# Search, turns and copies of a four-layer transformer kernel in a new order on each engine

### What does this kernel compute?

```python
# layer 1, shifted windows, 16 heads of 8
qkv = jnp.roll(h @ w_qkv + b_qkv, -SHIFT, axis=1).reshape(B, nw, WIN, 3, H, D)
...
# layer 1, top-16 cross-attention
scores = jnp.einsum('bqhd,bkhd->bhqk', q, k) / jnp.sqrt(jnp.float32(D)).astype(h.dtype)
top_s, top_i = jax.lax.top_k(scores, TOPK)          # TOPK = 16 of 77
attn = jax.nn.softmax(top_s, axis=-1)
...
# layer 3; anchor is the condition, the same for every position
combined = jnp.concatenate([nx, evidence, anchor], axis=-1)
router_logits = combined @ router_W + router_b
router_probs = jax.nn.softmax(router_logits, axis=-1)
h = jax.nn.silu(jnp.einsum('btc,ecr->bter', combined, e_w1) + e_b1)
expert_out = jnp.einsum('bter,erh->bteh', h, e_w2) + e_b2
routed = jnp.sum(expert_out * router_probs[..., None], axis=-2)
g = jax.nn.sigmoid(jax.nn.silu(combined @ gate_w1 + gate_b1) @ gate_w2 + gate_b2)
return x + g * (routed @ out_w + out_b)
```

### Which lines change?

In the search, `replace_first` of a group follows its `first_8` at once, groups 0 and 1; the last two steps of group 3 are done in two halves. ScalarE does two groups' exponentials first and the copies of the turned weights between them. GpSimd selects group 1 ahead of the gates of layer 2. TensorE has 14 idle products in this phase and no waits on steps of the search before them; it had 35. In the window phase it gets five after the scores and two after the first transposes. In the rotary phase the masked banks are opened while VectorE works on the keys, and ScalarE masks half of the keys. The experts' products with the condition become seven columns (`HB`), made ahead of the last MLP in place of six idle products and used as bias. The last norm's modulation and the copy of x go from ScalarE to VectorE. Layer 0's condition columns are made in two parts and those of layer 1 are spread otherwise.

```diff
             def window_attention(p):
...
                 scores(p)
+                idle(5, BQ)
                 pe.wait_ge(wexp_done.sem, wexp_done.count(p, 1))
                 transposes(p, 0)
+                idle(2, BK)
...
             def top_attention(p):
...
-                for c in (0, 1):
-                    pe.wait_ge(left_a_ready.sem, left_a_ready.count(p, c + 1))
-                    idle(5, BQ)
+                idle(4, BQ)
                 pe.wait_ge(kept["proto_kv_kept"], 1)
                 experts_out(BK, 4, 2 * NE).then_inc(made["e2o_b_made"], 1)
-                for step in (top_b, left_b_ready):
-                    for c in (0, 1):
-                        pe.wait_ge(step.sem, step.count(p, c + 1))
-                        idle(5, BQ)
                 pe.wait_ge(sel_ready.sem, sel_ready.count(p, 1))
                 transposes(p, 0)
-                for step in (left_a_ready, top_b):
-                    pe.wait_ge(step.sem, step.count(p, 3))
-                    idle(5, 0)
+                idle(3, 0)
                 pe.wait_ge(kept["e2o_b_kept"], 1)
+                pe.wait_ge(pt_ready[0].sem, pt_ready[0].count(p))
+                values(p, 0, start=True)
                 pe.wait_ge(sel_ready.sem, sel_ready.count(p, 2))
                 transposes(p, 1)
-                pe.wait_ge(pt_ready[0].sem, pt_ready[0].count(p))
-                values(p, 0, start=True)
+                idle(4, 1)
                 pe.wait_ge(pt_ready[1].sem, pt_ready[1].count(p))
                 values(p, 1)
-                pe.wait_ge(left_b_ready.sem, left_b_ready.count(p, 3))
-                idle(5, 1)
+                idle(3, 1)
...
                 last_transposes(p, 0)
-                last_transposes(p, 1)
                 pe.wait_ge(pt_ready[2].sem, pt_ready[2].count(p))
                 values(p, 2, stop=True)
+                pe.wait_ge(sel_last.sem, sel_last.count(p, 3))
+                last_transposes(p, 1)
...
             def top_16(p):
-                for pair in ((0, 1), (2, 3)):
-                    for step in (first_8, replace_first, next_8, replace_next):
-                        for c in pair:
-                            step(p, c)
...
+                for c in (0, 1):
+                    first_8(p, c)
+                    replace_first(p, c)
+                for step in (next_8, replace_next):
+                    for c in (0, 1):
+                        step(p, c)
+                for step in (first_8, replace_first, next_8):
+                    for c in (2, 3):
+                        step(p, c)
+                replace_next(p, 2)
+                select(p, 2, 3)
+                for half in range(2):
+                    j0 = half * CH // 2
+                    replace_next(p, 3, j0, j0 + CH // 2)
+                    select(p, 3, 4 + half, j0, j0 + CH // 2)
...
                 if kind == TOP:                      # ScalarE
+                    top_exps(p, 0)
+                    top_exps(p, 1)
                     keep_cond2()
-                    top_exps(p, 0)
                     keep_kv2()
-                    top_exps(p, 1)
                     keep_e2o_a()
+                    copy_pt(p, 0)
                     keep_e2o_b()
                     top_exps(p, 2)
-                    copy_pt(p, 0)
+                    copy_pt(p, 1)
                     top_exps(p, 3)
-                    copy_pt(p, 1)
...
                     select(p, 0)                     # GpSimd
+                    select(p, 1)
                     gates(2)
-                    select(p, 1)
...
             def turned_scores(p):
...
-                if kind == ROPE:
-                    for c in range(1, NCH):
...
-                        pe.matmul(bank(BST[c], 0, CH * P), self_mask_b[:, :],
-                                  ident_b[:, :].unsqueeze(1).broadcast_to([P, CH, P]), start=True, stop=False,
-                                  skip_group_check=True)
...
+            def rope_keys(p):                        # ScalarE; VectorE masks the first half only
+
+                act.wait_ge(rope_sum.sem, rope_sum.count(p))
+                for j in (2, 3):
+                    ins = act.activation(KM[:, j, :], k_roped[:, :], ACT.Copy, scale=heads[:, j:j + 1])
+                ins.then_inc(km_ready[1].sem, 1)
...
                 if p == 8:                           # weights_for
-                    idle(6, BXT)
+                    for j in range(NHB):
+                        ins = pe.matmul(bank(BQ, j * WIDE, (j + 1) * WIDE), w(3, "hidden", (3 * j + 2) * P),
+                                        cond.broadcast_to([P, WIDE]), start=True, stop=True)
+                    ins.then_inc(made["hidden3_made"], 1)
...
             def open_experts():
...
-                for j in range(4):
-                    hidden_part(j, 2, j == 3, False)
...
-                hidden_part(NHB - 1, 2, False, False)
-                pe.wait_ge(kept["e2o_a_kept"], 1)
-                hidden_part(5, 2, True, False)
...
             def proto():                             # ScalarE
-                act.activation(XC[:, :], bank(BX, X_AT, NX), ACT.Copy).then_inc(ready["x_copied"], 1)
-                modulate(PROTO_AT)
                 preload(ACT.Exp, PROTO_AT - 1)
...
             def proto():                             # VectorE
+                dve.wait_ge(var_ready.sem, var_ready.count(PROTO_AT))
+                dve.tensor_copy(XC[:, :], bank(BX, X_AT, NX)).then_inc(ready["x_copied"], 1)
+                dve.wait_ge(xnT_done.sem, xnT_done.count(PROTO_AT))
+                dve.tensor_scalar(HT[:, :], bank(BXT, XT_AT, XT_AT + P), vcol(3, "gamma"), vcol(3, "beta"), ALU.mult,
+                                  ALU.add).then_inc(h_ready.sem, 1)
```

More of the change, by code:

```diff
@@ L158, in build @@
         cols_raw = sb("cols_raw", [P, 9])
+        HB = sb("HB", [P, NHB])
         stats = sb("stats", [P, 6])
@@ L266, in build @@
         q_ready = event("q_ready", HEADS)
-        km_ready = event("km_ready", OWN_KV, 2)
+        km_ready = [event(f"km_ready{half}", OWN_KV) for half in range(2)]
         v_ready = event("v_ready", OWN_KV)
@@ L507, in norm @@
                 act.wait_ge(rstd_done.sem, rstd_done.count(p))
+                if p == PROTO_AT:
+                    act.wait_ge(ready["x_copied"], 1)
                 act.activation(XN[:, :], bank(BX, X_AT, X_AT + P), ACT.Copy, scale=rstd[:, 0:1]).then_inc(xn_ready.sem, 1)
@@ L511, in modulate @@
                 l = LAYER[p]
-                if l < 3 and p != 1:
+                if p != 1:
                     act.wait_ge(kept["ada0_kept" if p == 0 else f"cols{l}_kept"], 1)
@@ L519, in modulate @@
                 at = 2 * (p - 3 * l)
-                shift, scale = (vcol(3, "beta"), vcol(3, "gamma")) if l == 3 else (
-                    AG[:, l, at:at + 1], AG[:, l, at + 1:at + 2])
-                act.activation(HT[:, :], src, ACT.Identity, bias=shift, scale=scale).then_inc(h_ready.sem, 1)
+                act.activation(HT[:, :], src, ACT.Identity, bias=AG[:, l, at:at + 1],
+                               scale=AG[:, l, at + 1:at + 2]).then_inc(h_ready.sem, 1)
             def copy_q(p):
@@ L649, in experts @@
                         act.wait_ge(router_step, 2)
-                    act.activation(HE[:, j, :], hidden_block(j), ACT.Silu,
-                                   bias=vcol(3, "hidden", j)).then_inc(hidden_ready, 1)
+                    if j == 0:
+                        act.wait_ge(kept["hidden3_kept"], 1)
+                    act.activation(HE[:, j, :], hidden_block(j), ACT.Silu, bias=HB[:, j:j + 1]).then_inc(hidden_ready, 1)
                     if j == 1:
@@ L669, in _ @@
                     copy_v(p)
+                if kind == ROPE:
+                    rope_keys(p)
                 if kind in TURNED:
@@ L855, in scores @@
                     if kind in OWN_KV:
-                        pe.wait_ge(km_ready.sem, km_ready.count(p, i + 1))
+                        pe.wait_ge(km_ready[i].sem, km_ready[i].count(p))
                     for c in range(first, NCH):
@@ L955, in project_out @@
                 if more_cols:
-                    cols(1, "ada", 4, 6, 3)
+                    cols(1, "ada", 2, 4, 3)
                 else:
@@ L989, in turned_attention @@
                     pe.wait_ge(loaded["w0_mid"], 16)
-                    cols(0, "ada_ff", 0, 4, 7).then_inc(made["cols0_made"], 1)
+                    cols(0, "ada_ff", 2, 4, BX).then_inc(made["gates0_made"], 1)
                 subtract_maxima(p, 1)
-                pe.wait_ge(exp_done.sem, exp_done.count(p))
-                transposes(p, 0)
-                subtract_maxima(p, 2)
+                if p == 0:
+                    subtract_maxima(p, 2)
+                    pe.wait_ge(exp_done.sem, exp_done.count(p))
+                    transposes(p, 0)
+                else:
+                    pe.wait_ge(exp_done.sem, exp_done.count(p))
+                    transposes(p, 0)
+                    subtract_maxima(p, 2)
```

(93 more changed lines are left out.)

43 lines of the change are left out of this document (21 added, 22 removed).

### Where does the old version spend its time?

One profiled execution on the slowest core, in us unless ns is written; L12 is line 12 of the kernel. 1 busy time (PEld: TensorE's weight loads), 2 busy tenths in 40 slices (PEclk: granted clock), 3 DMA queues, 4 the chain that ended last, 5 costly groups with the idle time before them and its releaser, 6 DMA issues.

```text
span 127.2 us, 2433 instructions; the slowest of 8 cores (123.2 to 127.2 us)
## 1 busy us (share of the span) xinstructions
PE 113.4 (89%) x932; PEld 81.0 (64%) x940; DVE 53.9 (42%) x244; ACT 59.0 (46%) x175; POOL 18.2 (14%) x44
## 2 busy tenths in 40 slices
PE   7989998997984899899999899898899899998890
PEld 2459866795841666498455476755587487398790
DVE  6529652523157322299950111444752263000263
ACT  4535322863487203237243363446262359445860
POOL 6700110005120001016800001011000100102000
PEclk9999999999999657975699999999999999999999
DMA  3799999960000000000000000000000000000000
GB/s 94 131 284 317 310 349 310 341 237 5 0 3 0 5 0 0 0 0 5 0 0 0 3 0 0 5 0 0 0 0 5 0 0 0 5 3 0 0 0 21
DMA packets 1883, 7.74 MB, mean 61 GB/s; under 512 B 464, under 2 KB 1232, under 8 KB 1488
## 3 DMA queue, kind: packets, MB, share of 16 engines
q1 hardware_dynamic: 1728, 7.53, 19.1%
q10 hardware_dynamic: 144, 0.07, 0.2%
HBM read 7.53 MB, written 0.07 MB: 60 GB/s over the span
## 4 chain that ended last, share of the span: by engine, by line
PE 67%; issue 12%; ACT 11%; DVE 4%; POOL 3%; ACTq 0%; DVEq 0%; POOLq 0%
PE PS L713 18%; PE PS L717 6%; PE PS L941 3%; PE PS L893 3%; POOL rstd L420 3%; PE PS L865 3%; PE PS L730 3%; ACT HT L522 3%; PE PS L1135 3%; PE PS L902 3%; PE PS L923 3%; PE PS L1149 2%; PE PS L804 2%; PE PS L753 2%; ACT square L505 2%
## 5 line engine op out<-in xcount | busy, mean ns | idle before, releaser
L713 PE MATMUL PS<-zero_b 128*128 128x512 bf16 x103 | 31.2, 426 | 1.7 <-POOL zero_b L409 0.9
L713 PEld LDWEIGHTS PS<-zero_b 128*128 128x128 bf16 x111 | 12.2, 112 | 11.4 <-issue 5.3
L420 POOL TENSOR_TENSOR rstd<-var_eps,minus_half 128x1 f32<-128x1 f32 x10 | 5.6, 557 | 78.0 <-ACT square L505 77.9
L1360 DVE TENSOR_REDUCE MX<-PS 128x4 f32<-128x512 f32 (+2 forms) x20 | 9.7, 545 | 7.3 <-PE PS L865 6.7
L500 ACT ACT_TABLE_LOAD x8 | 10.3, 1283 | 0.1
L557 ACT ACTIVATE E<-PS,MX 128x128 f32<-128x128 f32 (+2 forms) x24 | 6.0, 341 | 8.1 <-DVE MX L1360 8.1
L902 PE MATMUL PS<-FIRST,E 128*77 128x128 f32 (+1 forms) x34 | 5.6, 280 | 2.0 <-ACT E L557 1.8
L600 ACT ACTIVATE ONT<-PS 128x128 f32<-128x128 f32 x6 | 1.7, 277 | 11.4 <-PE PS L953 11.4
L893 PE MATMUL PS<-FIRST,MX 128*128 128x128 f32 (+1 forms) x48 | 6.7, 275 | 0.1
L902 PEld LDWEIGHTS PS<-FIRST,E 128*77 128x77 f32 (+1 forms) x34 | 3.9, 144 | 3.6 <-ACT E L557 2.7
L508 ACT ACTIVATE XN<-PS,rstd 128x128 f32<-128x128 f32 x9 | 3.3, 367 | 6.0 <-POOL rstd L420 6.0
(11 more groups left out here) (274 smaller groups left out, 238.0 us busy)
## 6 DMA issues: line engine op xcount, KB each, us to landing
W<-in_w SPq DMA_DIRECT2D x1, 2052.5 KB, 24.0
W<-in_w SPq DMA_DIRECT2D x1, 1920.0 KB, 14.0
W<-in_w SPq DMA_DIRECT2D x1, 1600.0 KB, 18.9
W<-in_w SPq DMA_DIRECT2D x1, 768.0 KB, 7.7
W<-in_w SPq DMA_DIRECT2D x1, 320.0 KB, 6.5
W<-in_w SPq DMA_DIRECT2D x1, 192.0 KB, 5.2
W<-in_w SPq DMA_DIRECT2D x1, 128.0 KB, 3.8
TABLES<-in_tables SPq DMA_DIRECT2D x1, 128.0 KB, 13.8
```

The lines of the kernel that those rows point to most:

```text
L420: pool.tensor_tensor(rstd[:, :], var_eps[:, :], minus_half[:, :], ALU.pow).then_inc(rstd_done.sem, 1)
L713: pe.matmul(bank(at, 0, 512), zero_b[:, :].broadcast_to([P, P]), zero_b[:, :].broadcast_to([P, 512]), start=True, stop=True)
L1360: dve.tensor_reduce(MX[:, c, :], bank(c, 0, CH * n).rearrange("p (h k) -> p h k", h=CH), AX.X, ALU.max, negate=True).then_inc(max_done.sem, 1)
```

### What were the times without the change?

| what | before |
|---|---|
| median of 3 runs, us | 128.62 (128.56 to 128.78) |
| the profiled execution's own time, us | 129.03 |
| its span on the slowest core (core 2), us | 127.2 |
| spans of the eight cores, us | 123.2 to 127.2 |
| mean granted TensorE clock of the cores | 0.946 to 0.973 |
| busy, share of the span: TensorE / VectorE / ScalarE / GpSimd | 89% / 42% / 46% / 14% |
| idle products (L713) on core 2 | 103, 31.2 us |
| chain of waits: TensorE / issue / ScalarE / VectorE / GpSimd | 67% / 12% / 11% / 4% / 3% |

### Did it help?

Change in run time: -7.9%.

The changed kernel takes 118.38 us (median of 4 runs, 118.30 to 118.46) where the kernel before took 128.66 us in the same session (128.56 to 128.78): a ratio of 0.9213, 95% interval 0.9171 to 0.9255. The profiled execution took 118.46 us with a span of 116.7 us on its slowest core, which is core 0 (before: 129.03 us, and 127.2 us on core 2).

What follows compares the result with a forecast made beforehand. TensorE was taken to set the end in most of the span, with idle products ahead of ready work in the top-16 stage. Terms of 5.5, 1.5, 1.6, 0.8 and 0.2 us sum to 9.6 us: 119.0 us, range 116.3 to 122.0.

Steps and rivals of the forecast that it cites:

- The top-16 search: Top-16 stage: 14 idle products instead of 35, earlier exponentials and selections; group 2's transposes about 6 us earlier, counted 5.5 us.
- The clock in the shifted phase: Shifted window phase: seven idle products in gaps waiting for exponentials hold the clock; 2 us, counted at 1.5.
- The tail: End of kernel: condition products become bias columns, table load starts beside the last norm's modulation; 1.6 us.
- The rotary phase: Rotary phase: three mask products of 0.76 us leave the chain, half the key masking goes to ScalarE; 0.8 us.
- The first phases: First phases of the kernel: said to give 0.2 us, with no mechanism named.
- The way to the other side: Search, tail, next MLP: 21 fewer products leave the clock at half, ten more us, 129.5 us; chance of slower 0.04.

### Why was the prediction right, and where its steps were off?

The kernel went from 128.66 to 118.38 us; 119.0 us was forecast, with 116.3 to 122.0 as the range. The forecast was a sum of five terms worth 9.6 us. The spans of the slowest cores differ by 10.5 us, and the terms measured so:

**The top-16 search, counted at 5.5 us: held in size and main cause.** The reading was that TensorE's idle products stood ahead of work that was ready, that they held up a copy on ScalarE, and that the copy held up the exponential for the last selection. At full clock the phase went from 26.17 to 20.37 us, 5.80 us, and between the two slowest cores from 29.46 to 23.15. This is the main cause of the measured gain: with the 35 idle products put back in the changed kernel, and nothing else changed, it took 125.58 us, 7.2 us more. With TensorE's new list alone in the kernel before, it took 123.06 us (121.29 to 123.27), 5.5 us less than the 128.51 us beside it, and the phase 21.95 us at full clock; the new order on the other three engines is worth another 1.58 us, but only then. With the old products in front the phase took 27.03 us at full clock, 0.86 us more than before, of which TensorE's own new order of values and transposes explains 0.7 us. The prediction counted these as one gain and didn't see that the second hangs on the first. Its second half, the late last selection, was not on the path in the kernel before: the selection ended 2.9 us before the transposes that read it, which stood behind idle products and the transposes of group 2.

**The clock in the shifted phase, counted at 1.5 us: right mechanism, too small for the phase, near the mark in the time.** The step took half of 6 us of products at half clock, 3 us, made it 2 us for waits for copies and counted 1.5. On the cores whose clock had fallen the two phases up to the next norm went from 20.09 to 17.47 us, 2.6 us. With only these seven products added, the kernel before took 126.77 us and the clock stayed at full speed there on all cores. In the profiled executions without them (the kernel before and two variants) the clock fell there on 13 of 24 cores, in those with them (the changed kernel and four variants) on 0 of 40. The subtraction was the mis-sized part: 2.6 us of the 3 came back in the phase. In the time of the slowest core less of it arrives, since other cores, with the clock up there before or with a fall in the search, come to set the end: the seven products alone won 1.7 us by the medians (126.77 against 128.51 us; ratio 0.9895, 0.9801 to 0.9990), and taking them out of the changed kernel gave 119.74 us, 1.4 us more, with runs from 118.53 to 121.10.

**The tail, counted at 1.6 us: held in size.** The step made the experts' products with the condition a bias and let a table load run beside the last norm's modulation. From the last norm to the end the slowest cores went from 12.98 to 11.49 us, 1.49 us. The table load started 0.01 us behind the scaled copy of x on ScalarE, and the modulation ran beside it on VectorE in 0.42 us of the chain. Up to the modulation 0.95 us are won, from there to the exponentials 0.75, and behind them 0.2 us are lost. This was read from the two traces and not tried by itself.

**The rotary phase, counted at 0.8 us: wrong.** The step took three mask products (0.76 us) and half of the key masking off the chain because they were in it. The phase went from 13.65 to 13.62 us, and with this part put back the changed kernel took 118.34 us, the same as with it. A second chain ran beside the one shown: four maxima of the scores on VectorE, 2.48 us, which the next products read. When the masks left their place, a wait for a maximum filled it, so that only 0.28 us were won behind the start of the scores, and in their new place the masks delayed that start by 0.25 us. What the chain of waits shows is the path that ended last, not how far the next one is behind.

**The first phases, counted at 0.2 us:** the first cross-attention gave 0.45 us on every core, by a cause that no run separates. What the self-attention phase gave or cost is lost in its scatter of over 1 us between cores.

**The way to the other side, 129.5 us:** it said that with 21 products fewer the clock falls in the search and stays low through the next MLP. The fall exists: with none of the fourteen left, all eight cores fell, six of them first at 58 to 63 us, where no core of the changed kernel falls, and the kernel took 120.17 us. The slowest core was at half clock for 17 us and its search took 24.84 us, against 20.37 at full clock. But the clock was back before the next norm, and the MLP took 5.84 us against 5.83. With the fourteen, six cores fell, for 3.6 to 7.0 us each, and all were back by 60.3 us. The seven products of the window phase held the clock there on all cores. The 129.5 us don't come out of the step's own terms either: ten us on top of 119.0 are 129.0.

That the sum came out within 0.6 us of the measured time owes something to terms that cancel: the clock, the search and the first cross-attention gave 2.2 us more than counted on the slowest cores, and the rotary phase, the tail and the first stretch together 1.3 us less.

What stays open is why the clock still falls in the search on six of eight cores, at 52 to 54 us. In each of the eight kernels two to six of the eight cores fall at this place, 35 of 64 in all, 6.0 to 6.6 us behind the phase's norm, with 35, 14 or no idle products in the search. That points to what TensorE does up to there, where it waits for the norm and the queries, 0.19 and 0.55 us on core 0 of the changed kernel; it isn't shown, since filling those waits was not tried.

### What carries over to other kernels?

Idle products that hold the clock belong behind a wait that real work has anyway, in groups shorter than the wait. Where each group of them waits for a step of another engine, as the 35 did here, they hold up the real work behind them as work would. So compare, group by group, when the next real operand was ready with when its product started. And before a product is taken off the chain of waits, look at which engine runs beside it and when that one ends; the gain is at most the distance between the two.

### What did the runs show of the hardware?

- The fall of the granted clock is not the same from core to core or run to run for one program: in the kernel before, seven of eight cores fell in the window phase, and in the variant of the changed kernel without products there three of eight. Cores that didn't fall have the same stretch, 12.70 us, with and without the seven products, so in that wait the products cost nothing at all.
- The clock had two levels only, 1.00 and 0.50 of full speed. In every kernel that had idle products in the search, each fall in these two phases was over after about 3.5 or 7 us; without them two lasted 10 us and one 17 us. The Trainium skill, page "TensorE: Matmul & The Clock Gate", section "HAM oscillation — how this bites in real kernels", tells of a clock that falls again because of waits between bursts of products, there waits for transfers. Here it fell in stretches with next to no transfers (a DMA share of 0.00 to 0.01), and in the window phase behind two waits for ScalarE of 1.45 us and 0.38 us with 0.44 us of transposes between them. What of this lets it fall was not tried one by one.
- Twenty idle products of 128 x 512 in bf16 took 4.37 us at full clock, 0.22 us each, in the kernel before and in the changed kernel with its products put back, whatever the other engines did.
